# Wv transposed by VectorE during the first product, and one wait of TensorE moved

## What was changed

Wv is no longer loaded by two transfers as the other weights are, but by sixteen, each of one 128-row tile and one 128-column part, in which four neighbouring rows go to one partition. VectorE turns each tile in 32x32 blocks (`wv_turn`) at the end of each of the first product's last four tiles; a turned tile goes to a spare buffer or over the tile turned before. After the first product ScalarE and VectorE take the high and low parts of Wv^T from there. TensorE's 16 transposes are gone, its wait for U's last tile stands ahead of the last quarter of the second product's first tile, and VectorE's calls in the first product offer one more place for extra work.

```diff
--- before.py
+++ after.py
@@ -37,7 +37,6 @@
     x_t = x.rearrange("(t p) d -> p t d", p=P)
     wq_t = w_q.rearrange("(t p) d -> p t d", p=P)
     wk_t = w_k.rearrange("(t p) d -> p t d", p=P)
-    wv_t = w_v.rearrange("(t p) d -> p t d", p=P)
     x1_dram = nc.dram_tensor("x1_scratch", [N, D], f32).ap()
 
 
@@ -148,6 +147,14 @@
         return W_r[:, DT * n + t, 2 * D:3 * D]
 
 
+
+
+    def wv_blocks(t):
+        return w_tile(2, t).rearrange("p (g k) -> p g k", g=4)
+
+    def wv_turned(t):
+        return H_blk[:, :, :].rearrange("p g k -> p (g k)") if t == 0 else w_tile(2, t - 1)
+
     def bias_sum(n):
         return W[:, 6, n * D:(n + 1) * D]
 
@@ -175,6 +182,7 @@
         x_in0 = [sem(f"x_in0_{g}") for g in range(NQ)]
         bias_in = sem("bias_in")
         w_in = sem("w_in")
+        wv_in, wv_T, wv_hi, wv_lo = sem("wv_in"), sem("wv_T"), sem("wv_hi"), sem("wv_lo")
         arow_in = [sem(f"arow_in{i}") for i in range(2)]
         xt_in = [sem(f"xt_in{i}") for i in range(2)]
         x1_stored = [sem(f"x1_stored{i}") for i in range(2)]
@@ -280,10 +288,14 @@
                 sp.dma_start(bk_col[:, :], b_k.rearrange("(t p) -> p t", p=P)).then_inc(bias_in, 16)
 
             sp.wait_ge(lo_ready, NT // 2 * NQ)
-            for n, w_dram in enumerate((wq_t, wk_t, wv_t)):
+            for n, w_dram in enumerate((wq_t, wk_t)):
                 for h in range(2):
                     sp.dma_start(W[:, 2 * n + h, 0:2 * D].rearrange("p (t d) -> p t d", t=2),
                                  w_dram[:, 2 * h:2 * h + 2, :]).then_inc(w_in, 16)
+            for t in range(DT):
+                for b in range(4):
+                    sp.dma_start(wv_blocks(t)[32 * b:32 * b + 32, :, :],
+                                 w_v[t * P:(t + 1) * P, b * P:(b + 1) * P].rearrange("(i g) k -> i g k", g=4)).then_inc(wv_in, 16)
 
             sp.wait_ge(ring_used, RING2)
 
@@ -479,7 +491,7 @@
             def transpose_h(m, j):
 
                 pe.wait_ge(norm_ready, m + 1)
-                pe.wait_ge(wprod_lo, 2 * DT)
+                pe.wait_ge(wprod_lo, DT)
 
                 pe.wait_ge(h_T, m)
                 for a in range(DT):
@@ -491,6 +503,8 @@
                 if not isinstance(m, int) or m >= 2:
                     pe.wait_ge(x1_ready, m - 1)
                 for q in range(NQ):
+                    if isinstance(m, int) and m == 0 and q == NQ - 1:
+                        pe.wait_ge(u_ready, NT)
                     pe.wait_ge(lo_ready, NQ * m + RING2 + q + 1)
                     for k in range(QT):
                         t = QT * q + k
@@ -501,12 +515,6 @@
 
             pe.wait_ge(wsmall_ready, DT + 2)
             m_product(3)
-            for a in range(DT):
-                pe.wait_ge(wprod_lo, a + 1)
-                for e in range(DT):
-                    last = nc.tensor.transpose(Z[a][:, e * P:(e + 1) * P], features(w_tile(2, e), a), ident[:, :])
-                last.then_inc(wprod_done, 1)
-            pe.wait_ge(u_ready, NT)
             for m in range(2):
                 phase2(m, m)
             with pe.Fori(1, NT // 2 - 1) as i:
@@ -518,6 +526,7 @@
 
             def v_tile(t):
                 pe.wait_ge(hT_lo, NT)
+                pe.wait_ge(wv_lo, DT)
                 if t < 2:
                     pe.wait_ge(x1_ready, NT - 1 + t)
                 else:
@@ -676,7 +685,7 @@
 
             def weight_hi(n, t):
                 if (n, t) == (0, 0):
-                    act.wait_ge(w_in, 16 * 6)
+                    act.wait_ge(w_in, 16 * 4)
                     act.wait_ge(lo_ready, NQ * (NT - 4))
                 nc.scalar.activation(w_hi(n, t), w_tile(n, t), ACT.Copy).then_inc(w_hi_ready, 1)
 
@@ -726,6 +735,8 @@
 
                 if first == 0:
                     act.wait_ge(norm_ready, m + 1)
+                    if isinstance(m, int) and m == 0:
+                        act.wait_ge(wv_lo, 1)
 
                     if not isinstance(m, int) or m >= 1:
                         act.wait_ge(h_T, m)
@@ -734,6 +745,8 @@
 
             def h_hi(m, j):
                 act.wait_ge(h_T, m + 1)
+                if isinstance(m, int) and m == 0:
+                    act.wait_ge(wv_lo, DT)
                 turned = Z[j][:, :] if isinstance(m, int) and m == NT - 1 else normed[:, j, :]
                 nc.scalar.activation(HT[:, 0:DT, ds(m * P, P)], turned.rearrange("p (a n) -> p a n", a=DT),
                                      ACT.Relu).then_inc(hT_hi, 1)
@@ -751,14 +764,15 @@
                     h_move(m - 1, 1 - j, 2)
 
 
+            act.wait_ge(ring_used, RING2)
+            for t in range(DT):
+                act.wait_ge(wv_T, t + 1)
+                nc.scalar.activation(WvT[:, 0, :, t * P:(t + 1) * P], by_tile(wv_turned(t)), ACT.Copy).then_inc(wv_hi, 1)
             for a in range(DT):
                 act.wait_ge(wprod_done, a + 1)
                 nc.scalar.activation(by_tile(M_w[:, 0, a, :]), by_feature(Z[a][:, :]), ACT.Copy, scale=SCALE).then_inc(wprod_hi, 1)
                 if a == DT - 2:
                     a_hi(0, 0)
-            for a in range(DT):
-                act.wait_ge(wprod_done, DT + a + 1)
-                nc.scalar.activation(WvT[:, 0, a, :], Z[a][:, :], ACT.Copy).then_inc(wprod_hi, 1)
             for m in range(2):
                 phase2(m, m)
             with act.Fori(1, NT // 2 - 1) as i:
@@ -983,7 +997,7 @@
 
                 if (n, t) == (0, 0):
                     dve.wait_ge(bias_in, 32)
-                    dve.wait_ge(w_in, 16 * 6)
+                    dve.wait_ge(w_in, 16 * 4)
                 b_col = (bq_col, bk_col)[n][:, t:t + 1]
                 if t == 0:
                     nc.vector.tensor_scalar(bias_sum(n), w_tile(1 - n, t), b_col, None, ALU.mult).then_inc(bsum_step, 1)
@@ -1002,6 +1016,13 @@
                 nc.vector.tensor_tensor(w_lo(n, t), w_tile(n, t), w_hi(n, t).bitcast(f32),
                                         ALU.subtract).then_inc(w_lo_ready, 1)
 
+            def wv_turn(t):
+                dve.wait_ge(wv_in, 16 * 4 * DT)
+                if t >= 1:
+                    dve.wait_ge(wv_T, t)
+                nc.vector.transpose(wv_turned(t).rearrange("p (a i g) -> p g a i", a=DT, g=4),
+                                    wv_blocks(t).rearrange("p g (k a) -> p g a k", a=DT)).then_inc(wv_T, 1)
+
             def ones_and_bqk():
 
                 nc.vector.memset(ones, 1.0).then_inc(ones_ready, 1)
@@ -1025,6 +1046,7 @@
                 s_lo(m, 2)
                 more()
                 s_lo(m, 3)
+                more()
                 more()
                 more()
 
@@ -1040,14 +1062,18 @@
             with dve.Fori(FIRST // 2 + 1, NT // 2 - 2) as i:
                 for j in range(2):
                     phase1(2 * i + j, j)
-            phase1(NT - 4, 0, [(bias_row, 0, t) for t in range(DT)])
-            phase1(NT - 3, 1, [(bias_row, 1, t) for t in range(DT)])
-            phase1(NT - 2, 0, [(weight_lo, 0, t) for t in range(DT)])
-            phase1(NT - 1, 1, [(weight_lo, 1, t) for t in range(DT)])
+            phase1(NT - 4, 0, [(bias_row, 0, t) for t in range(DT)] + [(wv_turn, 0)])
+            phase1(NT - 3, 1, [(bias_row, 1, t) for t in range(DT)] + [(wv_turn, 1)])
+            phase1(NT - 2, 0, [(weight_lo, 0, t) for t in range(DT)] + [(wv_turn, 2)])
+            phase1(NT - 1, 1, [(weight_lo, 1, t) for t in range(DT)] + [(wv_turn, 3)])
             bias_row_lo(0)
             bias_row_lo(1)
             ones_and_bqk()
             u_lo(NT - 1, 1)
+            for t in range(DT):
+                dve.wait_ge(wv_hi, t + 1)
+                nc.vector.tensor_tensor(WvT[:, 1, :, t * P:(t + 1) * P], by_tile(wv_turned(t)),
+                                        WvT[:, 0, :, t * P:(t + 1) * P].bitcast(f32), ALU.subtract).then_inc(wv_lo, 1)
 
 
             dve.wait_ge(wsmall_done, 1)
@@ -1134,10 +1160,6 @@
                     a_blocks(0, 1, 0)
                     a_lo(0, 0)
                     a_blocks(0, 2, 0)
-            for a in range(DT):
-                dve.wait_ge(wprod_hi, DT + a + 1)
-                nc.vector.tensor_tensor(WvT[:, 1, a, :], Z[a][:, :], WvT[:, 0, a, :].bitcast(f32),
-                                        ALU.subtract).then_inc(wprod_lo, 1)
             dve.wait_ge(wsmall_ready, DT + 2)
             for m in range(2):
                 phase2(m, m)
```

## What the kernel has to compute

```python
def adjacent_mat(adj):
    adj = adj + jnp.eye(adj.shape[0], dtype=adj.dtype)
    deg = jnp.sum(adj, axis=1)
    dinv = jnp.where(deg > 0, deg ** (-0.5), 0.0).astype(adj.dtype)
    return dinv[:, None] * adj * dinv[None, :]

h = jnp.maximum(_layernorm(x), 0.0)
x = x + adj @ adjacent_mat((adj + adj.T) * 0.5) @ h      # first layer: two products with 2048 x 2048
h = jnp.maximum(_layernorm(x), 0.0)
q, k, v = h @ W_q.T + b_q, h @ W_k.T + b_k, h @ W_v.T + b_v
z = (q @ k.T) / sqrt(512) * adj
z = jnp.where(z == 0.0, -10000.0, z)
x = x + relu(softmax(z, axis=1) @ v)
```

## The kernel as it stood

| what | before |
|---|---|
| median of three runs | 867.41 us |
| time of the profiled execution | 867.16 us |
| its span in the trace | 865.4 us |
| TensorE matmuls busy | 841.1 us, 97% of the span |
| VectorE busy | 543.7 us, 63% |
| ScalarE busy | 256.6 us, 30% |
| granted TensorE clock, mean | 0.998 of full speed |
| chain that ended last | PE 86%, DMA 4%, DVE 3%, SyncE's queue 3% |

### Profiler output for the unedited kernel

How to read it: one execution, slowest core, us unless ns; L and a number is a source line. 1 busy time by engine, 2 the same in 40 slices (tenths; PEclk the granted TensorE clock), 3 DMA queues, 4 the chain that set the end, 5 groups by cost and what they waited for, 6 DMA issues and landing times.

```text
span 865.4 us, 11383 instructions
## 1 busy us (share of the span) xinstructions
PE 841.1 (97%) x3834; PEld 707.4 (82%) x3834; DVE 543.7 (63%) x1025; ACT 256.6 (30%) x508; POOL 91.4 (11%) x63
## 2 busy tenths in 40 slices
PE   4899999999999999999999999999999999999998
PEld 3787888888888888888899977888888888888886
DVE  2885533345477888888555466666663666666674
ACT  1554422234232222222212122312233122312242
POOL 0675000000002222222200000000000000000000
PEclk9999999999999999999999999999999999999999
DMA  9960004000278989885210455515555455515571
GB/s 344 386 243 0 1 1 145 0 0 0 42 130 170 170 170 170 171 170 121 74 49 0 92 103 122 121 67 118 122 122 109 74 121 121 118 53 123 123 117 49
DMA packets 175044, 95.90 MB, mean 111 GB/s; under 512 B 136864, under 2 KB 144800, under 8 KB 172960
## 3 DMA queue, kind: packets, MB, share of 16 engines
q1 hardware_dynamic: 166368, 91.51, 46.4%
q10 hardware_dynamic: 8640, 3.94, 1.7%
HBM read 66.33 MB, written 8.39 MB: 86 GB/s over the span
## 4 chain that ended last, share of the span: by engine, by line
PE 86%; DMA 4%; DVE 3%; SPq 3%; POOL 1%; issue 1%; ACT 1%; ACTq 0%; DVEq 0%
PE bank L258 28%; PE bank L260 28%; PE bank L259 28%; SPq L269 3%; DMA P_blk<-prob 2%; DMA S<-in_adj 2%; DVE P_T L879 1%; POOL H L1331 1%; ACT prob L785 0%; DVE S L917 0%; DVE bn L900 0%; SPq L277 0%; PE bank L414 0%; DVE prob L1171 0%; PE bank L396 0%
## 5 line engine op out<-in xcount | busy, mean ns | idle before, releaser
L258 PE MATMUL bank<-V,ring_hi 128*128 128x512 f32 x256 | 100.0, 391 | 4.0 <-DVE ring_lo L884 4.0
L258 PE MATMUL bank<-G_hi,ring_hi 128*128 128x512 f32 x256 | 101.9, 398 | 0.4 <-DVE G_lo L944 0.4
L260 PE MATMUL bank<-G_hi,ring_lo 128*128 128x512 f32 x256 | 99.8, 390 | 0.0
L258 PE MATMUL bank<-U,ring_hi 128*128 128x512 f32 x256 | 99.7, 389 | 0.0
L259 PE MATMUL bank<-G_lo,ring_hi 128*128 128x512 f32 x256 | 99.7, 389 | 0.0
L259 PE MATMUL bank<-V,ring_hi 128*128 128x512 f32 x256 | 99.6, 389 | 0.0
L260 PE MATMUL bank<-HT,q_T 128*128 128x512 f32 x256 | 99.6, 389 | 0.0
L260 PE MATMUL bank<-V,ring_lo 128*128 128x512 f32 x256 | 99.6, 389 | 0.0
L258 PE MATMUL bank<-HT,q_T 128*128 128x512 f32 x256 | 99.6, 389 | 0.0
L259 PE MATMUL bank<-HT,q_T 128*128 128x512 f32 x256 | 99.6, 389 | 0.0
L260 PE MATMUL bank<-U,ring_lo 128*128 128x512 f32 x256 | 99.6, 389 | 0.0
(11 more groups left out here) (131 smaller groups left out, 1453.3 us busy)
## 6 DMA issues: line engine op xcount, KB each, us to landing
S<-in_adj SPq DMA_DIRECT2D x16, 1024.0 KB, 14.5
A_blk<-in_adj SPq DMA_DIRECT2D x64, 256.0 KB, 5.2
prob<-in_adj SPq DMA_DIRECT2D x16, 1024.0 KB, 4.8
P_blk<-prob SPq DMA_DIRECT2D x60, 256.0 KB, 6.9
H<-in_x SPq DMA_DIRECT2D x4, 1024.0 KB, 14.1
x_in<-in_x SPq DMA_DIRECT2D x16, 256.0 KB, 2.6
x_scratch<-x_out SPq DMA_DIRECT2D x16, 256.0 KB, 2.1
x_in<-x_scratch SPq DMA_DIRECT2D x16, 256.0 KB, 2.7
```

The source lines that it names most:

```text
L258: nc.tensor.matmul(pe_out, hi_l, hi_r, start=first, stop=False)
L260: return nc.tensor.matmul(pe_out, lo_l, hi_r, start=False, stop=last)
```

## Measured

The kernel needs nearly the same time, 0.19% less.

The changed kernel takes 865.92 us, median of 22 runs (864.29 to 867.69); the kernel before took 867.38 us beside it, median of 22 runs (866.29 to 869.95). The ratio is 0.9981, 95% interval 0.9975 to 0.9988. The forecast was 865.4 us with a range of 864.5 to 866.6 us. In a later comparison the changed kernel took 865.35 us against 868.00 us, ratio 0.9969 (0.9957 to 0.9981).

What follows compares the result with a forecast made beforehand. The prediction took TensorE, issuing without a gap from the first stage's last matmul into the second product, as the bound. It summed 867.41 - 2.07 + 0.05 = 865.39 us and predicted 865.4 us, range 864.5 to 866.6 us.

Steps and rivals of the forecast that it cites:

- Main cause: Between weight products and second product: removing 16 transposes of Wv from gapless TensorE saves 2.07 us.
- The wait for the first low part: At the second product's start: VectorE's low part is ready at 242.61 us, before 242.72 us; 0.05 us allowed.
- The turns on VectorE: First product's last four tiles: four turns of about 1.10 us, worst some 0.5 us late, covered by the two-deep ring.
- The sixteen loads of Wv: The sixteen smaller loads of Wv were to run while the queues are nearly empty; no time was added for them.
- The high and low parts of Wv^T: Between 231.09 and 234.22 us on VectorE: about 2.5 us of work, start paced by ScalarE, ending near 234.3 us.
- the bias work: Behind the splitting of Wv into high and low parts: it was to move by 0.1 us.
- The other side: Second product overtakes its block rows; TensorE waits 2.07 us and about 1 us more, about 868.4 us; slower 0.05.
- The sum: Whole kernel: 867.41 - 2.07 + 0.05 = 865.39 us.
- the 0.2% that the prediction had held the most likely to be passed: Whole kernel: faster by over 0.2% was given 0.66, within 0.2% 0.29, slower 0.05.
- all that follows moves with TensorE: Behind the change: TensorE is busy all 184.90 us, so time taken off it there moves all that follows.

## Review

### Why the prediction was right, and where it fell short

**Main cause.** The change takes 16 transposes of 128x128 off TensorE at a place where TensorE issues without a gap; the next product starts at 242.71 us instead of 244.79 us, and what follows is that much earlier. With the transposes put back, and everything else of the change kept, the time returned to the old one: 867.75 us against 867.92 us, ratio 1.0000 (0.9991 to 1.0009). The prediction had named this, with 2.07 us.

**The wait for the first low part.** The prediction allowed 0.05 us because the low part ends at 242.61 us and the product wants it at 242.72 us. The product began at 242.71 us, right behind the last weight product, and waited for nothing. The term was 0.05 us too large.

**The turns on VectorE.** The prediction said 1.10 us for each turn of a Wv tile, the next low part of the first product 0.5 us late, and no cost. They took 1.10 to 1.16 us, the low part came 0.36 us late (206.91 us after 206.55 us), and TensorE reached the end of the first product at 230.17 us in both traces. The sixteen loads of Wv were issued by 151.5 us and took at most 6.0 us to land; the first turn came at 195.0 us.

**The high and low parts of Wv^T.** The prediction put this work of VectorE into a gap between 231.09 us and 234.22 us, to end near 234.3 us and move the bias work behind it by 0.1 us. They ended at 234.25 us, and the bias work started at 234.22 us as before; it didn't move.

**The other side.** The strongest way to a slower kernel, a second product that overtakes the block rows of adj, didn't happen: in the changed kernel TensorE is busy for all 187.00 us from 243 to 430 us, and the lead is 2.08 us at the start of the second product and still 2.08 us at the last piece of the scores' left side that ScalarE takes for the first four tiles of the third stage (428.51 us, before 430.59 us).

**The sum.** The prediction took 2.07 us off 867.41 us, added 0.05 us and came to 865.39 us; measured were 865.92 us, 1.46 us below the 867.38 us of the kernel before. That is 0.19%, just short of the 0.2% that the prediction had held the most likely to be passed; the interval, 0.12% to 0.25%, lies on both sides of it. In the later comparison the gain was 868.00 - 865.35 = 2.65 us, more than forecast. The step that doesn't hold in full is the one that all that follows moves with TensorE. It rested on the stretch from 245 to 430 us, where TensorE is always busy. In the third stage, which makes the softmax and its product with V, it isn't: it waits some 2 us twice, for probabilities that go through transfers and VectorE. In the profiled execution of the changed kernel the lead grew there from 2.08 to 2.68 us, mostly by a shorter first wait (1.59 us instead of 1.95 us), and then fell to 1.08 us, because the granted clock went to 0.50 behind the second wait and 24 matmuls took 7.19 us instead of 5.59 us. In another execution of the same kernel the clock stayed at 1.00 and the lead was 2.15 us at the same place.

**What is shown of the shortfall, and what isn't.** In the first 22 runs of the changed kernel the ten with a mean granted clock of 0.994 or less took 866.48 us on average and the twelve others 865.42 us. The others are 1.96 us faster than the 867.38 us of the kernel before, close to the forecast, so the shortfall of that comparison goes with the low clock. The transposes are worth the same in either kind: with them put back on TensorE and the rest of the change kept, the five runs at 0.994 took 868.58 us and the six above it 867.36 us, each some 2 us more than the changed kernel's of the same kind, though these are runs of another comparison.

That the low mean clock comes from the two waits is shown by filling them with matmuls: none of 22 such runs, of either kernel, had a mean under 0.995, while six of eleven runs of the kernel before had. The mean also counts the first 30 us, where the clock differs between executions and costs nothing: 0.88 and 0.78 at 20 to 30 us, and yet both traces reach the weight products at 230.17 us.

What stays open is the kernel before. The half clock itself was seen only in two profiled executions that hold the new work of VectorE, that of the changed kernel and that with the transposes put back, where the same 24 matmuls took 541.95 - 534.78 = 7.17 us. No profiled execution of the kernel before shows it, and there a low mean clock cost nothing (867.88 us on average for the six, 867.93 us for the five others). So it isn't shown that the half clock costs both kernels the same, and how much it costs the changed one on average isn't settled either: run beside its filled form, the changed kernel was only 0.24 us slower, but only one of its six runs had a low mean clock. Both comparisons of the changed kernel, -0.19% and -0.31%, have intervals that hold the 2.08 us of the trace, so the runs don't prove a loss of the change's own.

### What to carry to other kernels

Where one engine issues without a gap, work taken off it at that place is worth its row's time, and work given to an engine with gaps can be free where a buffer covers each piece: here a turn of 1.15 us made a low part 0.36 us late, and behind a two-deep ring TensorE did not wait. Follow the lead to the last row before believing it, though: in a later stage that waits for transfers, a gain of 2 us has the size of what the waits and the clock vary by from one execution to the next. A change of that size needs many runs, and an undo that brings the old time back says more than one pair of traces.

### What the runs showed of the hardware

TensorE's clock can fall to half behind a short wait in the middle of dense work: behind 2.07 us (changed kernel) and 1.95 us (transposes put back), after more than 20 us without a gap. The granted clock was 0.50 at 534 to 536 us in the first of these executions and at 536 to 538 us in the second, and 1.00 again from 538 us and from 540 us on. Behind waits of 2.02 and 1.97 us (kernel before, twice) and 2.08 us (changed kernel, another execution) it did not fall. So the length of the wait alone doesn't decide it.

At the two levels, 1.2 and 2.4 GHz, 512-column matmuls started 0.42 to 0.43 us and 0.23 us apart. The Trainium skill, page "TensorE: Matmul & The Clock Gate", section "Wait — 56ns, not 53.3ns?", gives 426.7 ns at 1.2 GHz and 215.7 ns at 2.4 GHz for 512 columns; the trace agrees with the first (533.61 - 533.19 = 0.42 us) and is some 0.01 us above the second (15 matmuls from 539.51 to 542.91 us, 0.227 us each), and the trace decides.

A turn of a 128x512 float32 tile in 32x32 blocks took 1.10 to 1.16 us on VectorE with the strided pattern, in place over another tile or into a spare buffer, where the turn with contiguous rows, which the second product uses, takes 0.71 us (at 239.33 us in the changed kernel).
